# Relative attention on one core: content products in the ring and context banks, key pieces ahead of the tables, turning tables a sequence early

## The chip, the cores and the metric

One Trainium2 chip, one of its cores. The metric is the device time of one execution in microseconds, median of the runs. TensorE is called PE in the rows, VectorE DVE, ScalarE ACT, GpSimd POOL, and SyncE, which here only issues DMAs, SP.

## What is computed

A two-layer tower over 4 sequences of 1024 tokens with 64 features: a gated linear attention on tokens, then relative attention (the part that the change touches), a causal attention with a mixture of experts, a sparse cosine attention, and a second mixture. The relative attention, cut from the reference:

```python
q = (x @ Wq + bq).reshape(B, S, H, dh)          # H = 4 heads of dh = 16
k = (x @ Wk + bk).reshape(B, S, H, dh)
v = (x @ Wv + bv).reshape(B, S, H, dh)
p = (pe @ Wpos).reshape(S, H, dh)               # pe: sines and cosines of the positions
content_score = jnp.einsum('bshd,bthd->bhst', q + u_bias, k)
pos_score = rel_shift(jnp.einsum('bshd,thd->bhst', q + v_bias, p))
score = (content_score + pos_score) / np.sqrt(D)
attn = jax.nn.softmax(score, axis=-1)
return jnp.einsum('bhst,bthd->bshd', attn, v).reshape(B, S, D) @ Wout + bout
```

`rel_shift` pads a column in front and reads the scores again one row later, so that left of the diagonal a query meets the positions behind it, and right of it, one row later, those ahead.

## The kernel before

The four sequences run one after another; every stage of one sequence is a block of instruction lists, one for each engine, tied together by semaphores that are waited for by count. Stage B is the relative attention. It needs scores in single precision, which it gets by splitting operands into a high and a low part.

**The order in stage B.** `attend_steps` writes out the order that all engines follow. First, for each head hh, three products P (hh, 0), (hh, 1), (hh, 2), each 128 x 1024; after head 0 also V, the values of all tokens. Then 32 row tiles (8 in each head) of 128 queries by 1024 keys: S, the scores, F, the fixing product, and, behind them, T, the transposes of the softmax, and AV, the context products. In the text row tile n is S n and F n, counted from 0.

**PSUM.** Eight banks: two wide tiles S[0], S[1] of two banks each, a ring of two banks R[0], R[1], and two context banks C[0], C[1] (L282 to L284). The S and P steps take S[0] and S[1] in turn (`self.wide`, `self.turn`, `bank`), and `wait_wide` (L766) makes TensorE wait until the step before the last has been read. F and T steps take R[0] and R[1] in turn, AV steps C[0] and C[1]; V writes C[0].

**The opening of a head.** Products 0 and 1 (weights `posw`) are the query turned by position: VectorE multiplies them by the turning tables `turn_cos` and `turn_sin` (L1711, `prepare_b`), GpSimd adds the two (L971), ScalarE copies the sum in the rounded format (L1400, in the rows L1343, where every such copy stands), and GpSimd subtracts for the low part (L975); for head 0 VectorE adds and subtracts itself (L1714, L1725). Product 2 (weights `qkw`) is the content: queries and keys. ScalarE copies it (L1398), VectorE makes its low parts for queries and keys (L1718, L1720). `prep_dve` counts four of VectorE's operations in each head: two multiplications, two low parts. Before all that ScalarE writes the input twice (`fm`, L1381, and `ones_stack`, L1383), and VectorE splits it (L1697, L1700); `B_fm` counts these four.

**SP's queue.** It runs in this order: the turning tables (L855), two copies of keys, then for each head four copies of 256 KB (L870; two wait for ScalarE's copy of the turned product, one for the keys' low part, one for GpSimd's subtraction) and, after head 0's third, key pieces 0 to 2. After head 3 come the rope tables of the next stage, C, into the same two tiles (L887), and then pieces 3 to 31 (`content_of`, L860). Piece n holds the content keys near the diagonal that row tile n's F step needs (L1117, L1118); it lies in one of three buffers and waits until row tile n - 3 is fixed. When stage C has put out its result (`C_out`), the next sequence's x is loaded (L903).

**Row tiles.** VectorE puts F's result in place at the diagonal (L1737, L1740) and takes the maximum (L1593), ScalarE the exponential (L1356). S n waits until the exponential of tile n - 2 has read its bank. The first T needs four exponentials.

`keep_busy` (L1068) issues matmuls whose result nobody reads, into R[1]. `prepare_b` on TensorE is L1077 to L1083, V is L1021.

## Time and profile before

| | |
|---|---|
| median of 3 runs | 2116.76 us (2116.47 to 2118.14) |
| profiled execution, its own time | 2118.36 us |
| its span, first to last instruction | 2116.6 us |
| TensorE busy | 1615.6 us, 76% of the span |
| VectorE busy | 1563.5 us, 74% |
| ScalarE busy | 1176.3 us, 56% |
| GpSimd busy | 494.1 us, 23% |
| mean granted TensorE clock | 0.838 of full speed |
| DMA | 103.58 MB, 49 GB/s in the mean |

Stage B opens at about 94, 601, 1110 and 1615 us. The shares are means over stages with different limits, so they don't say what an opening is worth; the rows further down are from the openings. A row of the timeline gives start and duration of an instruction (or of several merged ones) and, in brackets, how long its engine stood idle before it and what ended that. A granted clock of 1.00 is TensorE's upper level, 2.4 GHz, and 0.50 the lower, 1.2 GHz.

### The profile page before, as it was taken

Reading aid. Unit: us, or ns where it says so; the run is one execution under the profiler, and the core shown is the slowest. Engines: PE = TensorE matmul, PEld = TensorE weight load, DVE = VectorE, ACT = ScalarE, POOL = GpSimd, SP = SyncE. Lnnn points to the kernel's source line nnn. Section 1 sums busy time; section 2 is a strip of 40 time slices with the busy share of each in tenths; the row PEclk is TensorE's granted clock in tenths of the full one; section 3 lists DMA queues with packets and bytes.
Section 4 is the critical chain, followed back from the end, with each engine's and each line's share of the span. In section 5 each row is a group of like instructions: output and inputs, shape, how many; then the busy total and the mean of one; then the engine's idle time right before and its main releaser. Section 6 shows DMA issues by size and latency. Waiting matters only on the chain. (4 is left out here: it accounts for less than half of the span.)

```text
span 2116.6 us, 22644 instructions
## 1 busy us (share of the span) xinstructions
PE 1615.6 (76%) x7488; PEld 1161.1 (55%) x7488; DVE 1563.5 (74%) x2684; ACT 1176.3 (56%) x2066; POOL 494.1 (23%) x366
## 2 busy tenths in 40 slices
PE   4579888874868978874787987887487897887078
PEld 2358656633547856651555875664255685665054
DVE  5279886787468977778656988778846798767864
ACT  3147464574636737456463755556654573745647
POOL 5220101510541000421082000050145101024107
PEclk9779888887978979877886997898787897988588
DMA  7340200020042010003005020001103302001000
GB/s 288 95 115 12 92 1 6 21 102 28 6 99 65 23 76 1 6 29 111 10 11 144 19 95 1 6 17 64 70 0 79 89 11 90 1 1 60 1 10 6
DMA packets 33849, 103.58 MB, mean 49 GB/s; under 512 B 9114, under 2 KB 17628, under 8 KB 30253
## 3 DMA queue, kind: packets, MB, share of 16 engines
q1 hardware_dynamic: 32672, 99.07, 15.2%
q10 hardware_dynamic: 1053, 3.01, 0.4%
q8 instruction: 59, 0.97, 0.2%
q14 instruction: 65, 0.53, 0.1%
HBM read 67.27 MB, written 9.31 MB: 36 GB/s over the span
## 5 line engine op out<-in xcount | busy, mean ns | idle before, releaser
L836 DVE TENSOR_TENSOR probsT<-ring,probsT 128x512 fp32r<-128x512 f32 (+3 forms) x512 | 323.0, 637 | 94.8 <-ACT probsT L830 93.9
L830 ACT ACTIVATE probsT<-ring 128x512 fp32r<-128x512 f32 (+3 forms) x512 | 284.4, 557 | 183.3 <-PE ring L805 181.8
L805 PE MATMUL ring<-columns_sb,probs 128*128 128x128 f32 x1856 | 316.1, 288 | 60.4 <-ACT probs L1512 31.6
L950 POOL TENSOR_TENSOR probsT<-probs,probsT 128x512 fp32r<-128x512 f32 x224 | 291.0, 1299 | 185.4 <-ACT probsT L1343 168.8
L805 PEld LDWEIGHTS ring<-columns_sb,probs 128*128 128x128 f32 x1856 | 233.3, 147 | 145.1 <-DVE probsT L836 49.9
L1356 ACT ACTIVATE probs<-scores,nmax 128x1024 f32<-128x1024 f32 (+7 forms) x256 | 236.6, 924 | 72.9 <-DVE nmax L1593 72.9
L1593 DVE TENSOR_REDUCE nmax<-scores 128x1 f32<-128x1024 f32 (+7 forms) x256 | 252.2, 987 | 12.6 <-PE scores L1169 7.0
L505 POOL TENSOR_TENSOR st<-st,exponents 128x8 f32<-128x8 f32 (+2 forms) x36 | 53.9, 1500 | 755.9 <-DVE st L1875 358.9
L818 PE MATMUL context<-probsT,v_pad 128*128 128x512 f32 x448 | 199.9, 447 | 0.0
L1343 ACT ACTIVATE probsT<-probs 128x512 fp32r<-128x512 f32 x224 | 141.5, 632 | 87.8 <-PE context L1213 51.1
L821 PE MATMUL context<-probsT,v_pad 128*128 128x512 f32 x448 | 171.8, 384 | 5.9 <-DVE probsT L836 5.9
L2111 DVE TENSOR_TENSOR probs<-probs,ring 128x512 f32<-128x512 f32 x128 | 87.1, 687 | 85.2 <-PE ring L1202 54.4
L1025 PE MATMUL scores<-rounded,region 128*128 128x512 f32 x320 | 139.1, 435 | 9.6 <-DVE probs L1920 5.8
L1026 PE MATMUL scores<-rounded,region 128*128 128x512 f32 x320 | 135.5, 423 | 0.0
L1209 PE MATMUL context<-probsT,region 128*128 128x512 f32 x224 | 103.5, 462 | 26.2 <-POOL probsT L950 25.2
L1494 ACT ACTIVATE unread<-probs,cut 128x1024 f16<-128x1024 f32 x76 | 86.3, 1137 | 32.3 <-DVE cut L2004 25.9
L1166 PE MATMUL scores<-q_late,q 128*128 128x512 f32 (+1 forms) x192 | 76.0, 456 | 33.9 <-ACT probs L1356 23.6
L821 PEld LDWEIGHTS context<-probsT,v_pad 128*128 128x128 f32 x448 | 87.4, 195 | 11.6 <-DVE probsT L836 11.4
L985 POOL MEMSET q_late<- 64x1024 f32 x4 | 3.8, 948 | 383.9 <-PE ring L1118 383.9
L1213 PE MATMUL context<-probsT,region 128*128 128x512 f32 x224 | 93.4, 417 | 0.0
L818 PEld LDWEIGHTS context<-probsT,v_pad 128*128 128x128 f32 x448 | 88.7, 198 | 1.8 <-ACT probsT L830 0.8
L1278 PE MATMUL scores<-exponents,cut 128*1 128x1 f32 x8 | 0.8, 164 | 113.3 <-DVE cut L2046 113.3
(403 smaller groups left out, 3695.2 us busy)
## 6 DMA issues: line engine op xcount, KB each, us to landing
region<-kept_m_hi SPq DMA_DIRECT2D x4, 2304.0 KB, 11.8
region<-kept_e_hi SPq DMA_DIRECT2D x4, 2048.0 KB, 9.4
region<-kept_m_lo SPq DMA_DIRECT2D x4, 1536.0 KB, 6.6
a_gate<-in_gateT SPq DMA_DIRECT2D x12, 512.0 KB, 3.5
halves<-in_gateT SPq DMA_DIRECT2D x12, 512.0 KB, 4.4
q_late<-q SPq DMA_DIRECT2D x16, 256.0 KB, 4.1
region<-kept_e_lo SPq DMA_DIRECT2D x4, 1024.0 KB, 4.8
region<-region SPq DMA_DIRECT2D x12, 256.0 KB, 4.5
```

Source lines behind the costliest of these rows:

```text
L805: ins = nc.tensor.transpose(R[k % 2][:, chunk(a)], probs[:, x % 2, a, chunk(j)], ident[:])
L818: nc.tensor.matmul(C[x % 2][:, w:HALF], values(x, j), probsT[:, 0, m % SPLIT, w:HALF], start=(x < 2 and j == 0), stop=False, skip_group_ch ...
L821: nc.tensor.matmul(C[x % 2][:, w:HALF], values(x, j), probsT[:, 1, m % SPLIT, w:HALF], start=False, stop=(x >= self.groups - 2 and j == last),
L830: nc.scalar.activation(probsT[:, 0, m % SPLIT, w:HALF], R[k % 2][:, w:HALF], ACT.Copy)\
L836: nc.vector.tensor_tensor(probsT[:, 1, m % SPLIT, w:HALF], R[k % 2][:, w:HALF], f(probsT[:, 0, m % SPLIT, w:HALF]), ALU.subtract).then_inc ...
L950: nc.gpsimd.tensor_tensor(probsT[:, 1, n % SPLIT, :], hidden[:, n % 3, :], f(probsT[:, 0, n % SPLIT, :]), ALU.subtract)\
L1025: mm(bank, hi, x_stack[:, half(j)], start=True, stop=False)
L1026: return mm(bank, lo, x_stack[:, half(j)], start=False, stop=True)
L1209: mm(C[j][:], weights[:, q, :], probsT[:, 0, m % SPLIT, :], start=(q == 0), stop=False, skip_group_check=True)
L1343: return fn(dst, src, ACT.Copy)
L1356: fn(probs[:, g % 2, a, 0:w], att.bank("S", x, 0)[:, 0:w], ACT.Exp, bias=nmax[:, x:x + 1], accum_out=rsum[:, x:x + 1])\
L1593: v.tensor_reduce(nmax[:, n:n + 1], att.bank("S", n, 0)[:, 0:width], X, ALU.max, negate=True)\
```

## The change

1. The ring's two banks and the context's two banks are each allocated as one wide tile, with R and C as halves of them. Product 2 of heads 0 and 2 goes to the ring's tile, of heads 1 and 3 to the context's, and no longer takes a turn in S (`self.wide`, `bank`). A new `wait_content` lets head 1's wait for the values' low parts and later ones for the head before the last. F of row tile 0 waits until head 2 is read, the first AV until head 3 is.
2. After F of row tiles 1 and 2 TensorE waits until head 3 is read and issues 8 and 2 matmuls into C[1] whose result nobody reads (`keep_context_busy`).
3. SP issues the rope tables behind piece 11, where they stood in front of piece 3.
4. The turning tables are loaded at the head of the block in the first sequence only; for the others SP issues them one sequence earlier, behind the load of x, counted on `rope_loaded`.
5. VectorE's second split of the input waits for its own first one alone, and TensorE for three counts of `B_fm` in place of four.

```diff
--- before.py
+++ after.py
@@ -280,8 +280,8 @@
 
 
         S = [ctx.enter_context(nc.psum_tensor(f"scores{i}", [P, T], F32)) for i in range(2)]
-        R = [ctx.enter_context(nc.psum_tensor(f"ring{i}", [P, HALF], F32)) for i in range(2)]
-        C = [ctx.enter_context(nc.psum_tensor(f"context{i}", [P, HALF], F32)) for i in range(2)]
+        ring_wide, context_wide = (ctx.enter_context(nc.psum_tensor(name, [P, T], F32)) for name in ("ring", "context"))
+        R, C = ([wide[:, j * HALF:(j + 1) * HALF] for j in range(2)] for wide in (ring_wide, context_wide))
 
         def f(ap):
 
@@ -716,6 +716,11 @@
                 mix_out(pe, range(NC))
 
 
+        def keep_context_busy(pe, times):
+
+            for k in range(times):
+                nc.tensor.matmul(C[1][:], posw_hi[:, 0, 0:P], k1[:, half(k % 2)], start=True, stop=True)
+
         def start_again(names):
 
             for name in names:
@@ -743,7 +748,7 @@
                 self.ring = [s for s in self.steps if s[0] in "TF"]
                 self.slot = {s: k for k, s in enumerate(self.ring)}
 
-                self.wide = [s for s in self.steps if s[0] in "SP"]
+                self.wide = [s for s in self.steps if s[0] in "SP" and (s[0], s[2]) != ("P", 2)]
                 self.turn = {s: k for k, s in enumerate(self.wide)}
 
             def s(self, what):
@@ -770,9 +775,18 @@
                     if kind == "S":
                         eng.wait_ge(self.s(self.scores_read), x + 1)
                     else:
-                        eng.wait_ge(self.s("prep_dve"), 4 * x + (1, 2, 4)[j])
+                        eng.wait_ge(self.s("prep_dve"), 4 * x + (1, 2)[j])
+
+            def wait_content(self, eng, hh):
+
+                if hh == 1:
+                    eng.wait_ge(self.s("v_lo"), H)
+                elif hh > 1:
+                    eng.wait_ge(self.s("prep_dve"), 4 * (hh - 1))
 
             def bank(self, *step):
+                if (step[0], step[2]) == ("P", 2):
+                    return (ring_wide, context_wide)[step[1] % 2]
                 return S[self.turn[step] % 2]
 
             def width(self, x, j):
@@ -784,7 +798,10 @@
                     if after_scores and (kind, x, j) == ("T", 0, 0):
                         after_scores()
                     if kind == "P":
-                        self.wait_wide(pe, self.turn[(kind, x, j)])
+                        if j == 2:
+                            self.wait_content(pe, x)
+                        else:
+                            self.wait_wide(pe, self.turn[(kind, x, j)])
                         prepare(x, j, self.bank(kind, x, j)).then_inc(self.s("prep"), 1)
                     elif kind == "S":
                         self.wait_wide(pe, self.turn[(kind, x, j)])
@@ -795,7 +812,12 @@
                         make_values()
                     elif kind == "F":
                         self.wait_slot(pe, self.slot[(kind, x, j)])
+                        if x == 0:
+                            pe.wait_ge(self.s("prep_dve"), 4 * (H - 1))
                         fix(x, R[self.slot[(kind, x, j)] % 2]).then_inc(self.s("scores"), 1)
+                        if x in (1, 2):
+                            pe.wait_ge(self.s("prep_dve"), 4 * H)
+                            keep_context_busy(pe, (8, 2)[x - 1])
                     elif kind == "T":
                         k, w = self.slot[(kind, x, j)], self.width(x, j)
                         self.wait_slot(pe, k)
@@ -811,6 +833,8 @@
                         last = 4 * (x % 2) + 3 if self.causal else NC - 1
                         if m == 0 and self.name == "D" and self.woven:
                             pe.wait_ge(sem("A_mix_copied"), 2)
+                        if m == 0 and self.name == "B":
+                            pe.wait_ge(self.s("prep_dve"), 4 * H)
                         if m == 0:
                             pe.wait_ge(self.s("v_hi"), 1 if self.name == "D" else H)
                             pe.wait_ge(self.s("v_lo"), 1 if self.name == "D" else H)
@@ -851,8 +875,13 @@
 
                 @block.sync
                 def _(sp):
-                    for dst, src in ((turn_cos, "rot_cos"), (turn_sin, "rot_sin")):
-                        sp.dma_start(dst[:], t[src]).then_inc(sem("rot_loaded"), 16)
+                    def load_tables(names, done):
+
+                        for dst, src in zip((turn_cos, turn_sin), names):
+                            sp.dma_start(dst[:], t[src]).then_inc(done, 16)
+
+                    if seq == 0:
+                        load_tables(("rot_cos", "rot_sin"), sem("rot_loaded"))
                     sp.wait_ge(sem("kept"), 80)
                     for dst, src in ((k2_more, k2), (k2_late_more, k2_late)):
                         sp.dma_start(f(dst[0:D]), f(src[0:D])).then_inc(sem("B_copied2"), 16)
@@ -882,11 +911,11 @@
                         sp.wait_ge(sem("B_prep_turn"), 2 * hh + 2)
                         copy(b_q2_late[hh][D:P, :], b_q2[hh][D:P, :])
 
-                    sp.wait_ge(sem("B_prep_dve"), 4 * H - 2)
-                    for dst, src in ((turn_cos, "rope_cos"), (turn_sin, "rope_sin")):
-                        sp.dma_start(dst[:], t[src]).then_inc(sem("rope_loaded"), 16)
                     for n in range(3, H * NC):
                         content_of(n)
+                        if n == NC + 3:
+                            sp.wait_ge(sem("B_prep_dve"), 4 * H - 2)
+                            load_tables(("rope_cos", "rope_sin"), sem("rope_loaded"))
                         if n == NC:
                             sp.dma_start(f(c_lo.rearrange("p k n -> p (k n)")), kept["qk_lo"]).then_inc(sem("C_loaded"), 16)
 
@@ -902,6 +931,7 @@
                         sp.wait_ge(sem("C_out"), 2)
                         sp.dma_start(fm2[0:D, :], t["xT"][seq + 1:seq + 2].rearrange("o d t -> (o d) t"))\
                           .then_inc(sem("x_loaded"), 16)
+                        load_tables(("rot_cos", "rot_sin"), sem("rope_loaded"))
 
                     sp.wait_ge(sem("M_down"), 2 * NQ)
                     sp.wait_ge(sem("M_by_token"), 1)
@@ -923,9 +953,10 @@
                         sp.wait_ge(sem("A_mix_copied"), 2)
                         sp.wait_ge(sem("E_down"), NG + 1)
                         bring_mix(sp)
-                    sp.wait_ge(sem("rot_loaded"), 32)
+                    if seq == 0:
+                        sp.wait_ge(sem("rot_loaded"), 32)
                     sp.wait_ge(sem("M_loaded"), 48)
-                    sp.wait_ge(sem("rope_loaded"), 32)
+                    sp.wait_ge(sem("rope_loaded"), 64 if more else 32)
                     sp.wait_ge(sem("C_loaded"), 16)
                     sp.wait_ge(sem("E_loaded"), 48)
                     if more:
@@ -1072,7 +1103,7 @@
 
                     turn(xn, sem("x_turned"))
                     keep_busy(7)
-                    pe.wait_ge(sem("B_fm"), 4)
+                    pe.wait_ge(sem("B_fm"), 3)
                     pe.wait_ge(sem("padded"), 1)
                     def prepare_b(hh, k, bank):
                         hi, lo = (qkw_hi, qkw_lo) if k == 2 else (posw_hi, posw_lo)
@@ -1694,9 +1725,7 @@
 
 
                     dve.wait_ge(sem("B_fm"), 1)
-                    x_hi = v.tensor_copy(b_stack[0:D, :], fm[0:D, :])
-                    x_hi.then_inc(sem("B_fm"), 1)
-                    dve.wait_ge(sem("B_fm"), 3)
+                    step(v.tensor_copy(b_stack[0:D, :], fm[0:D, :]))
                     v.tensor_tensor(b_stack[D:P, :], fm[0:D, :], f(b_stack[0:D, :]), ALU.subtract)\
                         .then_inc(sem("B_fm"), 1)
 
@@ -1705,7 +1734,7 @@
                         dve.wait_ge(sem("B_prep"), PREP * hh + k + 1)
                         if k < 2:
 
-                            if hh + k == 0:
+                            if seq + hh + k == 0:
                                 dve.wait_ge(sem("rot_loaded"), 32)
                             where = b_late_turn[hh] if k else b_q1_turn[hh]
                             v.tensor_tensor(where, bank[:], (turn_cos, turn_sin)[k][:], ALU.mult).then_inc(done, 1)
```

## Rows read from the trace of the kernel before

**Rows 1.** Windows: us; busy PE, PEld, DVE, ACT, POOL; clock, DMA share, GB/s

```profile
648.00:652.00 4.00, 3.08 (x12) 2.89 (x13) 1.82 (x3) 0.66 (x2) 0.00 (x0) 0.50 0.06 16
...
656.00:745.00 89.00, 87.03 (x561) 73.92 (x560) 84.65 (x139) 63.66 (x112) 1.90 (x2) 1.00 0.14 44
```

**Rows 2.** Waits of VectorE, 601 to 656 us: us in total, times, longest

```profile
DVE scores L1737 <- PE ring L1118: 6.2, 4, 2.7
```

**Rows 3.** TensorE's timeline, second sequence: start, us, instruction, [idle, ended by]

```profile
602.73 3.33 PE L1071 MATMUL ring<-k,posw_hi 128*128 128x512 f32 x7
...
618.00 0.80 PE L1081 MATMUL scores<-ones_stack,qkw_lo 128*128 128x512 f32 x1 [1.98 <-DVE q_turn L1711]
...
642.03 0.69 PE L1104 MATMUL scores<-k,q 128*128 128x384 f32 x1 [1.66 <-ACT probs L1356]
...
648.92 0.48 PE L1118 MATMUL ring<-region,q 128*128 128x130 f32 x1 [1.93 <-DMA region<-k]
```

**Rows 4.** SP's timeline: load of x, next issue; second opening's last issues

```profile
346.11 0.51 SPq L903 DMA_DIRECT2D fm<-in_xT  x1
409.01 0.34 SPq L469 DMA_DIRECT2D a_gate<-in_gateT  x1
...
640.70 0.57 SPq L870 DMA_DIRECT2D late_more<-q_last  x1
641.31 1.18 SPq L887 DMA_DIRECT2D turn_cos<-in_rope_cos  x1
...
643.72 11.75 SPq L866 DMA_DIRECT2D region<-k  x6
```

**Rows 5.** Timeline of GpSimd and ScalarE, second sequence: head 1's add, and the last head's copy

```profile
619.22 2.36 POOL L971 TENSOR_TENSOR late_turn<-q_turn,late_turn 128x1024 f32<-128x1024 f32 x1 [16.31 <-DVE late_turn L1711]
...
637.11 1.06 ACT L1343 ACTIVATE region<-cosb 128x1024 fp32r<-128x1024 f32 x1 [0.98 <-POOL cosb L971]
...
638.18 1.28 ACT L1356 ACT_TABLE_LOAD   x1
...
638.31 2.36 POOL L975 TENSOR_TENSOR region<-cosb,region 64x1024 fp32r<-64x1024 f32 x1 [1.23 <-ACT region L1343]
```

**Rows 6.** VectorE's timeline, second sequence

```profile
605.44 1.22 DVE L1700 TENSOR_TENSOR v_d<-fm,v_d 64x1024 fp32r<-64x1024 f32 x1 [0.41 <-ACT ones_stack L1383]
...
608.52 1.23 DVE L1711 TENSOR_TENSOR q_turn<-scores,turn_cos 128x1024 f32<-128x1024 f32 x1 [1.86 <-DMA turn_sin<-in_rot_sin]
...
621.24 1.27 DVE L1718 SCALAR_TENSOR_TENSOR q<-rounded,columns_sb,scores 64x1024 fp32r<-64x1024 f32 x1 [2.17 <-ACT rounded L1343]
```

**Rows 7.** Timelines of the first, third and fourth sequence

```profile
111.85 2.37 POOL L971 TENSOR_TENSOR late_turn<-q_turn,late_turn 128x1024 f32<-128x1024 f32 x1 [15.75 <-DVE late_turn L1711]
...
128.72 1.06 ACT L1343 ACTIVATE region<-cosb 128x1024 fp32r<-128x1024 f32 x1 [0.98 <-POOL cosb L971]
...
1117.04 1.22 DVE L1711 TENSOR_TENSOR q_turn<-scores,turn_cos 128x1024 f32<-128x1024 f32 x1 [1.28 <-PE scores L1082]
...
1127.75 2.36 POOL L971 TENSOR_TENSOR late_turn<-q_turn,late_turn 128x1024 f32<-128x1024 f32 x1 [15.74 <-DVE late_turn L1711]
...
1145.67 1.06 ACT L1343 ACTIVATE region<-cosb 128x1024 fp32r<-128x1024 f32 x1 [0.98 <-POOL cosb L971]
...
1623.36 1.23 DVE L1711 TENSOR_TENSOR q_turn<-scores,turn_cos 128x1024 f32<-128x1024 f32 x1 [2.46 <-DMA turn_sin<-in_rot_sin]
...
1634.06 2.36 POOL L971 TENSOR_TENSOR late_turn<-q_turn,late_turn 128x1024 f32<-128x1024 f32 x1 [16.91 <-DVE late_turn L1711]
...
1651.28 1.06 ACT L1343 ACTIVATE region<-cosb 128x1024 fp32r<-128x1024 f32 x1 [0.67 <-POOL cosb L971]
```

**Rows 8.** DMAs: landing of copies (KB, us) and of L866's pieces, and TensorE's wait

```profile
late_more<-q_last SPq DMA_DIRECT2D x4, 256.0 KB, 4.4
...
  PE ring L1118: 8.0, 4
...
DMA to landing us min/median/max: 1.7/1.8/5.5
```

## The prediction

> **What bounds the kernel now.** I read the page for the whole, then the windows, the waits and the timeline of the stretch that the diff touches: the opening of the relative attention (stage B), which runs once in each of the 4 sequences. The second sequence, 601 to 656 us, is worked here; the other three repeat it.
>
> First the windows [rows 1]. From the seventh row tile on stage B is a full loop: of 89 us VectorE is busy 84.65 and TensorE 87.03, at a granted clock of 1.00. A loop that is full moves as a block: if it starts earlier, it ends earlier by as much. Nothing of the loop is changed, so the question is when it starts. Just ahead of it, at 648 to 652 us, VectorE is busy for 1.82 of 4 us and the clock stands at 0.50.
>
> Second the waits [rows 2]: VectorE's largest wait in the opening is for the fixing product of a row tile (L1118), 6.2 us in 4 waits.
>
> Third the timeline, read backwards. The fixing product of row tile 3 starts at 648.92, after 1.93 us of idle that a DMA ended [rows 3]. That DMA is a piece of keys of 32 KB, issued at 643.72 behind the two rope tables of 512 KB each (641.31 the first) and behind four copies, the last at 640.70 [rows 4]. The first of those copies waits for ScalarE's copy of head 3's turned product, which ends at t = 637.11 + 1.06 = 638.17 [rows 5]. So two spans make the opening: up to t, and from t to the product, 648.92 - 638.17 = 10.75 us.
>
> Up to t four heads run one after another, each with three products (0, 1, 2) in two wide PSUM tiles. Product 2 of head 1 waits for the tile of product 0 (618.00, 1.98 us of idle for TensorE [rows 3]), and VectorE then waits 2.17 us for ScalarE's copy of it (621.24 [rows 6]).
>
> **Term a: up to t.** With product 2 in its own tile, it waits for the head before the last, which is long done; for head 1 it waits for the four low halves of the values, which stand ahead of head 1's first VectorE product, so it moves forward. Products 0 and 1 of the next head no longer wait for VectorE to finish with product 2. VectorE's gaps close. What is late next is GpSimd: in each head after the first it adds (2.36), ScalarE copies (1.06), and GpSimd subtracts (2.36) [rows 5], and the next head's add waits for that subtraction. Between copy and subtraction the rows leave 0.14 (638.17 to 638.31); with 0.03 and 0.06 for the other two hand-overs (estimates) a head takes 6.01, and from head 1's add to t it is 6.01 + 6.01 + 2.36 + 0.03 + 1.06 = 15.5 us. Before, this stretch took 638.17 - 619.22 = 18.95 here [rows 5]; in the first, third and fourth sequence (each end is the start of ScalarE's copy plus 1.06) 129.78 - 111.85 = 17.93, 1146.73 - 1127.75 = 18.98 and 1652.34 - 1634.06 = 18.28 [rows 7]. Gains: 2.4, 3.45, 3.5, 2.8.
>
> The start of that stretch moves too. VectorE's split waits 0.41 us for ScalarE's second write (605.44 [rows 6]); its own semaphore leaves some 0.05 (estimate), so 0.36. Then VectorE waits 1.86 us for the turning tables (608.52 [rows 6]), where the products alone would let it wait 1.28 (1117.04 [rows 7]): 0.58 more. In the fourth sequence it waits 2.46 (1623.36 [rows 7]): 1.18 more; in the third none. With the tables loaded a sequence ahead these go. In the first sequence they are loaded as before, and I count nothing. So 0, 0.94, 0.36, 1.54.
>
> a = 2.4 + 4.4 + 3.85 + 4.35 = 15.0 us. Bounds: each head now needs its products in time, and at the lower clock the first matmul of such a set took 0.80 us [rows 3]; if that costs 1 us per sequence, a is 11; if GpSimd's chain starts a little earlier still, 18.
>
> **Term b: from t to the product.** The pieces 3 to 11 now go ahead of the tables. The last copy is issued 2.5 us after t and lands 4.4 us later [rows 4, 8], at t + 6.9; the piece follows it. I take t + 7.4, against 10.75: 3.35 us. The landing times give the same: a piece takes 1.8 us in the median, 5.5 at worst [rows 8], and this one 648.92 - 643.72 = 5.2, so 3.4 too many. The wait stands in all four sequences (4 times, 8.0 us [rows 8]), so b = 4 x 3.35 = 13.4.
>
> The Trainium skill (DMA: Bandwidth & Descriptors, Anatomy of one DMA) gives the moving part of a DMA as its bytes over 436 GB/s, so the two tables would hold the queue for an estimated 2.4 us; b would be 9.6 by that and the time 2092.2. The 5.2 us here against 1.8 speak for more, and I stay with the rows.
>
> TensorE must be there as well. From t: ScalarE's table load 1.28 [rows 5], the first exponential, then row tile 2 at t + 2.6 (before, it waited for the same exponential, 642.03 [rows 3]). Row tiles 2 and 3 took from 642.03 to 648.92 - 1.93 = 646.99, 4.96 us, at the lower clock; with two filler products of 0.48 (3.33 / 7 [rows 3]) that is t + 8.5, at the higher clock about t + 5.6. The DMA's t + 7.4 lies between. So b has 3.85 per sequence as its best (the piece lands with the copy) and, with the eight fillers in front of row tile 2 delaying it by 0.8 more at the lower clock, t + 9.3 or 1.45 as its worst.
>
> **Costed at nothing.** The fillers (8 and 2 per sequence, behind row tiles 1 and 2): TensorE waits there for an exponential anyway; uncovered they cost the 0.96 and 0.8 just counted. The new waits on TensorE (head 2 read before row tile 0 is fixed, head 3 read before the fillers and before the first context product): row tiles 2 and 3 are queued behind them, but these need the first exponential, which comes after ScalarE has done with head 3; without that cover 0.5 us each (estimate). The rope tables, now behind piece 11, pass in front of piece 12, which is issued after row tile 9 and wanted three row tiles, over 9 us, later; the longest landing was 5.5 [rows 8]. They are read only in the next stage. The next turning tables follow the load of x (346.11) on SP's queue, which issues nothing more until 409.01 [rows 4]; the tiles they overwrite were last read before that. The wide tiles are the same banks under other names.
>
> **Sum.** a + b = 28.4 us. The profiled execution took 2118.36 (span 2116.6), 1.6 above the median of 2116.76, which is within the spread of the three runs; the saving is taken from the median: 2116.76 - 28.4 = 2088.4.
>
> **Rivals.**
> *The lower clock eats into b.* TensorE pauses between head 3 and row tile 2 as it does now; if it comes back at half clock, the product starts at t + 9.3: b = 5.8, gain 20.8, 2096.0. For it: 0.50 over 648 to 652 [rows 1]. Against: row tiles 0 and 1 and the fillers now run close together before it. The Trainium skill (TensorE: Matmul & The Clock Gate, A second HAM failure mode) has the same: a TensorE that idles briefly between groups of matmuls swings between its two clocks. 0.20.
> *The copies hold the piece, not the tables.* Then b is 0 and only a is left: 2101.8. For it: the four copies, 1 MB, are unchanged. Against: 5.2 us for a piece that follows 1 MB of tables. 0.06.
> *It doesn't do what it says.* The heads stay as far apart as before because ScalarE or GpSimd already set their pace, and only the entry moves, 2.8 us: 2114. Against: GpSimd's stretch of 18.95 holds only 15.5 of work. 0.04.
> *Slower: the lower clock lasts into the loop.* At half clock the loop's 87 us of matmuls in 89 [rows 1] take about twice as long, so each microsecond so run adds about one. From 7.1 us per sequence on (28.4 / 4) the change loses; with 12 it ends at 2116.76 - 28.4 + 48 = 2136. For it: products sent early leave longer pauses ahead of row tile 2. Against: the loop stands at 1.00 now, after an opening with longer waits. 0.05.
>
> **How the numbers follow.** The forecast, 2088.4, has 0.65. Its bounds: a 11 to 18 and b 5.8 to 15.4, so gains of 16.8 to 33.4, 2083 to 2100; with 1 to 2 us for the spread of runs 2081 to 2101, which takes in the first rival and leaves out the others, 0.15, and some of the tails. A run of this kernel tells 0.2%, 4.2 us, from no change. Faster: 0.65 + 0.20 + 0.06 = 0.91; within 0.2%: 0.04; slower: 0.05.
>
> **What would show it.** Term a: VectorE's wait of 2.17 before the second head's split gone or near 1, GpSimd's stretch from head 1's add to ScalarE's last copy near 15.5 in all four sequences, no wait on the turning tables after the first. Term b: the piece issued about 3 us after t, not 5.6, and the product of row tile 3 near t + 7.4; the wait that ends there says whether DMA or TensorE is last. Loop: 1.00, and as long as before. I am wrong if GpSimd's stretch stays at 18, if row tile 3 still waits over 9 us from t, or if the time saved at the loop's start is missing at its end.

## The result, and the profile after

| | us | ratio to before, 95% interval |
|---|---|---|
| before, 4 runs beside it | 2117.45 (2116.47 to 2121.15) | |
| after, 4 runs | 2081.93 (2076.89 to 2085.34) | 0.9827 (0.9804 to 0.9851) |
| after once more, 5 runs (run 9 below) | 2082.62 (2080.53 to 2085.02) | 0.9840 (0.9822 to 0.9857) |

The forecast was 2088.4 with 2081 to 2101. The first ratio puts the kernel after at 0.9827 x 2116.76 = 2080.1, just under the low end, the second at 2082.9: faster, as forecast, and by some 6 to 8 us more than the likeliest case said. The profiled execution of after took 2085.34 (span 2083.6), 33.0 below that of before, so traces account for 33.0 of the gain.

The windows of after, the stretch around row tile 3's fix and then 89 us of the loop (us; busy PE, PEld, DVE, ACT, POOL; clock, DMA share, GB/s), answer to [rows 1]:

```profile
635.50:639.50 4.00, 2.22 (x15) 1.75 (x14) 2.50 (x6) 1.19 (x3) 0.00 (x0) 1.00 0.10 25
642.60:731.60 89.00, 87.04 (x561) 73.90 (x560) 84.65 (x139) 64.07 (x112) 1.89 (x2) 1.00 0.17 55
```

The loop is what it was, 87.04 and 84.65 of 89 us at 1.00; it only starts earlier. What changed ahead of it is the clock: 1.00, where 0.50 stood. The waits of VectorE in the second opening (us in total, times, longest) answer to [rows 2] and to the waits in [rows 6]:

```profile
DVE scores L1766 <- PE ring L1149: 5.5, 2, 3.4
...
DVE q_turn L1740 <- PE scores L1113: 1.5, 1, 1.5
...
DVE q L1747 <- ACT rounded L1374: 0.3, 1, 0.3
```

The wait of 2.17 before the second head's low parts is down to 0.3, and no wait for the turning tables is left. VectorE still waits 5.5 us for the fixing products, now in two waits, for row tiles 2 and 3. The timeline of the same opening, all engines in order of time (start, us, engine, instruction, [idle, ended by]), answers to [rows 3 to 6]:

```profile
598.78 0.69 DVE L1728 CAST v_d<-fm 64x1024 fp32r<-64x1024 f32 x1 [5.34 <-ACT fm L1412]
...
602.21 1.23 DVE L1740 TENSOR_TENSOR q_turn<-scores,turn_cos 128x1024 f32<-128x1024 f32 x1 [1.49 <-PE scores L1113]
...
612.91 2.38 POOL L1002 TENSOR_TENSOR late_turn<-q_turn,late_turn 128x1024 f32<-128x1024 f32 x1 [15.57 <-DVE late_turn L1740]
...
625.80 0.30 DVE L1766 COPY_PREDICATED scores<-masks_sb,ring 128x129 f32<-128x129 int32 x1
...
627.26 1.06 ACT L1374 ACTIVATE region<-cosb 128x1024 fp32r<-128x1024 f32 x1 [4.19 <-POOL cosb L1002]
...
628.34 1.28 ACT L1387 ACT_TABLE_LOAD   x1
...
629.63 1.11 ACT L1387 ACTIVATE probs<-scores,nmax 128x1024 f32<-128x1024 f32 x1
...
630.89 0.44 PE L1135 MATMUL scores<-k,q 128*128 128x384 f32 x1 [2.92 <-ACT probs L1387]
...
631.49 10.60 SPq L895 DMA_DIRECT2D region<-k  x6
...
636.50 0.33 PE L1149 MATMUL ring<-region,q 128*128 128x130 f32 x1 [0.83 <-DMA region<-k]
...
644.77 0.30 DVE L1766 COPY_PREDICATED scores<-masks_sb,ring 128x129 f32<-128x129 int32 x1
```

Read it with five marks, which each opening of each kernel has: the split (598.78), head 1's add on GpSimd (612.91), t (627.26 + 1.06 = 628.32), VectorE's fix of row tile 3 (0.36 behind the start of TensorE's product at 636.50), and its fix of row tile 6 (644.77), from which the loop runs. The add lies 10.70 behind VectorE's first multiplication (602.21) in all kernels and sequences. So an opening is *entry* (598.78 to 602.21: 3.43) + 10.70 + *chain* (add to t: 15.41) + *t to tile 3* (8.54) + *tile 3 to 6* (7.91) = 45.99. The chains of the first, third and fourth sequence [rows 7] are 15.39, 15.38 and 15.38 now, and TensorE's wait for the piece [rows 8] is left in the first two sequences alone. The sums over the four sequences, read in the same way, with each profiled execution's rest (the loop's end to the next split, or to the program's end; the stretch ahead of the first split, 97 to 98 us and in run 2 93.7, stands in no column; run 5 is a single run):

| kernel | entry | chain | t to 3 | 3 to 6 | openings | loops | rest | median, us |
|---|---|---|---|---|---|---|---|---|
| before | 16.14 | 74.14 | 45.57 | 35.11 | 213.76 | 317.2 | 1488.0 | 2117.45 |
| after | 13.63 | 61.55 | 31.17 | 32.78 | 181.93 | 317.2 | 1487.2 | 2081.93 |
| 1: tables first | 13.42 | 61.59 | 45.51 | 35.12 | 198.43 | 317.2 | 1488.8 | 2103.60 |
| 2: content in scores | 14.01 | 73.83 | 35.46 | 35.17 | 201.27 | 317.2 | 1483.5 | 2099.72 |
| 3: no fillers | 13.60 | 61.63 | 30.94 | 33.69 | 182.63 | 317.1 | 1482.1 | 2081.72 |
| 4: turning tables late | 13.79 | 61.71 | 31.08 | 33.77 | 183.12 | 317.3 | 1485.1 | 2083.25 |
| 5: one table first | 13.72 | 61.56 | 39.34 | 34.65 | 192.06 | 317.2 | 1485.2 | 2094.30 |
| 6: pieces first | 13.18 | 61.72 | 27.07 | 32.24 | 176.99 | 317.2 | 1485.0 | 2078.27 |
| 7: sum by VectorE | 13.70 | 55.93 | 34.06 | 33.75 | 180.23 | 317.2 | 1485.6 | 2080.99 |
| 8: sum, pieces, order | 13.98 | 55.78 | 30.53 | 35.93 | 179.01 | 317.2 | 1484.9 | 2080.41 |
| 9: after again | 13.69 | 61.53 | 31.38 | 33.86 | 183.25 | 317.2 | 1485.7 | 2082.62 |
| 10: pieces, table load | 13.65 | 61.79 | 18.30 | 34.08 | 170.62 | 317.2 | 1484.6 | 2071.87 |
| 11: pieces, 18 fillers | 13.49 | 61.61 | 23.15 | 36.90 | 177.96 | 317.2 | 1485.5 | 2079.79 |
| 12: run 10, no fillers | 13.54 | 61.77 | 24.69 | 37.07 | 179.85 | 317.1 | 1482.3 | 2078.27 |

Of the 33.0 us, 213.76 - 181.93 = 31.8 lie in the openings; no run shows the other 1.2 to be the change's. The rest runs from 1482 to 1489 among executions whose code there is the same but for where tables are loaded, which is why the openings are compared and not only the times.

### The profile page after: what moved, and what is told of

Read it like the earlier page. It is cut to its first block and busy times, and to the rows that moved or that the text cites. A ratio compares the mean times of both kernels' runs of the same rounds, so it can differ in the third digit from the quotient of the medians.

```text
span 2083.6 us, 22722 instructions
## 1 busy us (share of the span) xinstructions
PE 1594.2 (77%) x7528; PEld 1146.9 (55%) x7528; DVE 1563.1 (75%) x2684; ACT 1175.9 (56%) x2066; POOL 494.7 (24%) x366
## 5 line engine op out<-in xcount | busy, mean ns | idle before, releaser
L1102 PE MATMUL ring<-k,posw_hi 128*128 128x512 f32 x224 | 86.6, 533 | 1.1 <-DVE work L1868 1.1
```

## The experiments

Theory 1: term a and term b hold, GpSimd's chain sets t, the tables' place sets when the piece lands, and what b missed is the clock behind row tile 3. The rivals: the copies or TensorE set row tile 3's product, or the surplus is the drift of the rest.

### Run 1: the rope tables in front of piece 3 again

```diff
+                    sp.wait_ge(sem("B_prep_dve"), 4 * H - 2)
+                    load_tables(("rope_cos", "rope_sin"), sem("rope_loaded"))
                     for n in range(3, H * NC):
                         content_of(n)
-                        if n == NC + 3: ...
```

> The kernel after, with the two rope tables back in front of the first key piece (piece 3); everything else stays. Theory 1 (the tables held the piece, and their removal is what term b gained): ScalarE's last copy comes as early as in the kernel after (head 1's add to t 15.4 us), but the fixing product of row tile 3 goes back from t + 7.1 to 8.1 to about t + 10.8 in every sequence, its wait ended by a DMA; the time is 11 to 17 us above the kernel after. Rival (the four copies or TensorE set that product, and the gain came from the higher clock that the fillers leave): the product stays at or below t + 8.5, and the time within 4 us of the kernel after.

Measured: 2103.60, ratio 0.9934 (0.9911 to 0.9958), 21.7 above after; openings +16.5. SP's and TensorE's timelines of run 1, second sequence:

```profile
634.80 1.18 SPq L881 DMA_DIRECT2D turn_cos<-in_rope_cos  x1
636.02 1.14 SPq L881 DMA_DIRECT2D turn_sin<-in_rope_sin  x1
637.21 12.62 SPq L895 DMA_DIRECT2D region<-k  x6
...
638.72 0.27 PE L1118 MATMUL ring<-k_late,q_late 128*128 128x130 f32 x1
643.17 0.47 PE L1148 MATMUL ring<-region,q 128*128 128x130 f32 x1 [4.18 <-DMA region<-k]
```

TensorE is ready and waits 4.18 us for the piece. It went into this wait at the upper clock (0.27 us for 130 columns) and came out of it at the lower (0.47), as the window behind it shows:

```profile
642.30:646.30 4.00, 3.13 (x12) 2.94 (x13) 1.87 (x4) 0.69 (x1) 0.00 (x0) 0.50 0.04 10
```

The chain stays at 15.4, but t to tile 3 is 45.51 again (45.57 before), and tile 3 to 6 is 35.12 again (35.11 before). So part 3 alone is all of b, and between these two executions it is 14.3 + 2.3 = 16.7 us, not 13.4. The openings fit the expected 11 to 17 us; the median, 21.7, lies above it, and where the other 5 us come from is not shown.

### Run 2: the content products in the wide tiles again

```diff
-                self.wide = [s for s in self.steps if s[0] in "SP" and (s[0], s[2]) != ("P", 2)]
+                self.wide = [s for s in self.steps if s[0] in "SP"]
...
-                        eng.wait_ge(self.s("prep_dve"), 4 * x + (1, 2)[j])
+                        eng.wait_ge(self.s("prep_dve"), 4 * x + (1, 2, 4)[j])
```

(and without `wait_content`, the fillers and the new waits: the kernel before with parts 3 to 5)

> The kernel before with parts 3 to 5 of the change alone: the content products go back into the two wide tiles of the scores, and the fillers and the new waits are gone. Theory 1 (the shared wide tiles kept GpSimd's chain apart): head 1's add to t goes back from 15.4 to 17.9 to 19.0 us in all four sequences, which is 12.2 us in sum, and with the fillers' clock another 0 to 4: the time is 12 to 17 us above the kernel after. Rival (the turning tables and the pieces, not the tiles, brought the stretch together): it stays near 15.4 and the time within 4 us of the kernel after.

Measured: 2099.72, ratio 0.9927 (0.9902 to 0.9952), 17.8 above after; openings +19.3. GpSimd's and ScalarE's timelines of run 2:

```profile
618.09 2.37 POOL L990 TENSOR_TENSOR cosb<-q_more_turn,cosb 128x1024 f32<-128x1024 f32 x1 [1.99 <-DVE cosb L1728]
...
625.49 2.37 POOL L990 TENSOR_TENSOR cosb<-q_more_turn,cosb 128x1024 f32<-128x1024 f32 x1 [1.43 <-DVE cosb L1728]
...
628.97 1.28 ACT L1375 ACT_TABLE_LOAD   x1
631.57 1.12 ACT L1375 ACTIVATE probs<-scores,nmax 128x1024 f32<-128x1024 f32 x1 [1.31 <-DVE nmax L1612]
```

GpSimd waits for VectorE's products again, and the chain costs 73.83 - 61.55 = 12.3 us more, as forecast (12.2). The other 7 were not in the expectation at this size: VectorE comes to row tile 0 only behind t, so the first exponential waits 1.31 us more behind its table load, and row tile 2 runs at the lower clock in all four sequences, row tile 3 still in the second and fourth. Part 1 thus moved row tiles 0 and 1 to the near side of t (VectorE fixes row tile 0 at 625.80 in after, 2.5 us before t; 0.7 behind it in before).

### Run 3: no fillers

```diff
-                        if x in (1, 2):
-                            pe.wait_ge(self.s("prep_dve"), 4 * H)
-                            keep_context_busy(pe, (8, 2)[x - 1])
```

> The kernel after without the ten filler products per sequence behind row tiles 1 and 2, and without the wait in front of them. Theory 1 (what the prediction missed of term b is the higher clock that the fillers leave behind row tile 3): the fixing products of row tiles 3 to 6 take 8.5 to 9.2 us again in place of 7.9, that of row tile 3 comes 0 to 1 us later, and the time is 2 to 6 us above the kernel after. Rival (the excess is a drift of the other stages, and the fillers do nothing): the opening is as in the kernel after to 0.2 us per sequence, and the time within 2 us of it or below.

Measured: 2081.72, ratio 0.9844 (0.9820 to 0.9868), and openings of 182.63, between the two of after (181.93 and 183.25). The expectation of theory 1 missed: the fillers are not what brought the surplus. Row tile 2 starts at the lower clock without them (TensorE's timeline of run 3, second sequence: its first matmul takes 0.69 for 384 columns, 0.44 in after),

```profile
629.29 0.69 PE L1132 MATMUL scores<-k,q 128*128 128x384 f32 x1 [5.96 <-ACT probs L1384]
```

but with them the clock falls inside row tile 2 all the same, and the two fillers behind it take 1.16 us at the lower clock: in the third and fourth sequence both kernels fix row tile 3 at t + 7.5 to 7.6.

### Run 4: the turning tables in their own sequence

```diff
-                    if seq == 0:
-                        load_tables(("rot_cos", "rot_sin"), sem("rot_loaded"))
+                    load_tables(("rot_cos", "rot_sin"), sem("rot_loaded"))
...
-                        load_tables(("rot_cos", "rot_sin"), sem("rope_loaded"))
```

> The kernel after with the turning tables loaded in each sequence's own turn, as before. By the prediction's entry gain: VectorE's wait in front of its first product with them comes back by 0.6 us in the second sequence and 1.2 in the fourth, the third keeps what it has, and the time is 1.8 us above the kernel after, less than a run of it can tell. Rival (the early load also frees the queue for what follows): the pieces land later too, and t to the fixing product of row tile 3 grows by over 0.5 us in the sequences after the first, for 4 us or more in sum.

Measured: 2083.25, ratio 0.9842 (0.9819 to 0.9866); entry 13.79 against 13.63. VectorE's timeline of run 4, second and fourth sequence:

```profile
601.64 1.23 DVE L1737 TENSOR_TENSOR q_turn<-scores,turn_cos 128x1024 f32<-128x1024 f32 x1 [1.37 <-PE scores L1110]
...
1598.24 1.22 DVE L1737 TENSOR_TENSOR q_turn<-scores,turn_cos 128x1024 f32<-128x1024 f32 x1 [1.67 <-DMA turn_sin<-in_rot_sin]
```

Only the fourth sequence waits for the table again, 0.4 us longer than after. The second table landed 5.9 and 6.3 us after its issue in these two sequences, against 6.9 and 7.5 in before; part 4 is worth what that landing happens to exceed. Neither theory's loss is seen at its full size: t to tile 3 is unchanged, so the rival falls, and the 1.8 us came to some 0.4. Why the table landed sooner than in before is not shown.

The third sequence of this run tells when the piece lands if TensorE is early. TensorE's timeline there:

```profile
1130.48 0.44 PE L1132 MATMUL scores<-k,q 128*128 128x384 f32 x1 [2.59 <-ACT probs L1384]
...
1135.05 0.33 PE L1146 MATMUL ring<-region,q 128*128 128x130 f32 x1 [1.36 <-DMA region<-k]
```

Here t is 1127.91 and the clock stayed up behind the pause of 2.59 us. TensorE was ready at t + 5.8 (forecast for the higher clock: t + 5.6), waited 1.36 us for the piece, and the product came at t + 7.14 (forecast by the DMA: t + 7.4).

### Run 5: one table in front of the piece

```diff
+                    sp.wait_ge(sem("B_prep_dve"), 4 * H - 2)
+                    sp.dma_start(turn_cos[:], t["rope_cos"]).then_inc(sem("rope_loaded"), 16)
                     for n in range(3, H * NC):
                         content_of(n)
                         if n == NC + 3:
-                            sp.wait_ge(sem("B_prep_dve"), 4 * H - 2)
-                            load_tables(("rope_cos", "rope_sin"), sem("rope_loaded"))
+                            sp.dma_start(turn_sin[:], t["rope_sin"]).then_inc(sem("rope_loaded"), 16)
```

> The kernel after with one of the two rope tables (the cosines, 512 KB) back in front of piece 3, the other behind piece 11. It prices a table in the piece's way. With two tables in front, VectorE's fix of row tile 3 came 10.9 to 12.0 us after t, with none 7.5 to 8.5. Theory 1 (the piece waits for the bytes that are moved ahead of it): one table costs half, 1.7 to 2.0 us, so the fix comes at t + 9.4 to 10.0, its product's wait ended by a DMA. Rival (a table moves at the rate of the Trainium skill, DMA: Bandwidth & Descriptors, Anatomy of one DMA, an estimated 1.2 us for 512 KB, so that the two tables cost more than their bytes): t + 8.7 to 9.0, most of the cost coming with the second table. Second rival (TensorE hides one table): t + 7.5 to 8.5, as in the kernel after.

Measured: 2094.30 in a single run; the fix of row tile 3 at t + 9.64, 10.45, 9.53 and 9.73, the wait ended by the piece in all four. TensorE's timeline of run 5, second sequence:

```profile
639.27 0.33 PE L1150 MATMUL ring<-region,q 128*128 128x130 f32 x1 [2.74 <-DMA region<-k]
```

(39.34 - 31.17) / 4 = 2.0 us for the first table, (45.51 - 39.34) / 4 = 1.5 for the second. Theory 1 said 1.7 to 2.0 and a fix at t + 9.4 to 10.0, which the second sequence passes by 0.45; both rivals (t + 9.0 at most) fall. An estimate by the Trainium skill (DMA: Bandwidth & Descriptors, Anatomy of one DMA), where a fit made on GpSimd's queue gives the data movement as the bytes over 436 GB/s, is 1.2 us for a table and 2.4 for both. On SP's queue here both together cost 3.6 us, and the rows decide.

### Run 6: pieces 3 and 4 ahead of head 3's copies

```diff
                     for hh in range(H):
+                        if hh == H - 1:
+                            content_of(3)
+                            content_of(4)
                         sp.wait_ge(sem("B_prep_act"), 2 * hh + 2)
...
-                    for n in range(3, H * NC):
+                    for n in range(5, H * NC):
```

> The kernel after with pieces 3 and 4 issued ahead of head 3's four copies too, so that neither tables nor copies stand in their way. Theory 1 (in the kernel after the copies were last only by a little: TensorE waited 0.83 us for the piece in the second sequence, nothing in the third and fourth): the product of row tile 3 comes 0.8 us sooner in the first two sequences and as before in the others, 1 to 2 us in all, which is within the scatter. Rival (the copies still set it everywhere): it comes at about t + 5.6 in all four, 1.5 to 2.5 us sooner each, 6 to 10 us in all.

Measured: 2078.27, ratio 0.9812 (0.9794 to 0.9831); the interval overlaps those of after. Row tile 3 is fixed at t + 4.58, 7.51, 7.50 and 7.48, in after at 7.63, 8.55, 7.50 and 7.50. The timeline of TensorE in the first sequence of after and then of run 6 shows the largest change:

```profile
133.93 0.47 PE L1149 MATMUL ring<-region,q 128*128 128x130 f32 x1 [2.77 <-DMA region<-k]
```

```profile
130.81 0.28 PE L1152 MATMUL ring<-region,q 128*128 128x130 f32 x1
```

In the third and fourth sequence theory 1 holds: TensorE was last. In the second the gain was 1.0 (0.8 expected). In the first it was far off (0.8 expected, 3.05 measured): there the copies were the last thing by 2.77 us, since no table load stands in front of the first exponential, and TensorE came to row tile 3 at the upper clock.

### Run 7: head 3's sum on VectorE

```diff
+                            if hh == H - 1 and k == 1:
+                                dve.wait_ge(done, 4 * hh + 2)
+                                v.tensor_tensor(b_late_turn[hh], b_q1_turn[hh], b_late_turn[hh], ALU.add)\
+                                    .then_inc(sem("B_last_turn"), 1)
```

(GpSimd leaves out this add; ScalarE and GpSimd wait for `B_last_turn`)

> The kernel after with the sum of head 3's turned product made by VectorE (1.22 us) in place of GpSimd (2.38 us), which does not wait for GpSimd's subtraction of head 2. Theory 1 (GpSimd's chain sets t, as term a said): t comes 2.5 to 2.9 us sooner after head 1's add, 12.5 to 12.9 in place of 15.4. The end moves less, since VectorE's fixes of row tiles 0 and 1 now stand 1.2 us later and the first exponential waits for them: the fix of row tile 6 comes 0 to 1 us sooner per sequence, 0 to 4 us in all. Rival (ScalarE's or VectorE's own work sets t): head 1's add to t stays above 14.5 and the time is the same or, by VectorE's 1.2 us, up to 5 us longer.

Measured: 2080.99, ratio 0.9825 (0.9809 to 0.9842). The chain falls to 13.94, so GpSimd did set t, but it gains 1.4 us per sequence and not 2.5 to 2.9. The timelines of VectorE and GpSimd in run 7 say why:

```profile
620.89 2.39 POOL L1009 TENSOR_TENSOR region<-cosb,region 64x1024 fp32r<-64x1024 f32 x1 [1.23 <-ACT region L1377]
...
621.67 2.70 DVE L1753 TENSOR_TENSOR cosb<-q_more_turn,cosb 128x1024 f32<-128x1024 f32 x1
```

The sum took 2.70 us on VectorE, where the same sum of head 0 takes 1.22 (after, 604.60). GpSimd's subtraction ran to 623.28, and 623.28 + 1.1 is where VectorE ended. As expected, little reached the loop: row tiles 0 and 1 are fixed later, and the openings gain 1.7 us.

### Run 8: head 3's sum on VectorE, pieces first, no fillers, and row tiles 0 and 1 fixed before head 3's low parts

```diff
+                    steps = list(AB.steps)
+                    last = steps.index(("P", H - 1, 2))
+                    steps.insert(steps.index(("F", 1, 0)), steps.pop(last))
+                    fixed_1 = steps.index(("F", 1, 0))
+                    steps[fixed_1 - 1:fixed_1 + 1] = steps[fixed_1 - 1:fixed_1 + 1][::-1]
```

(on VectorE; with the edits of runs 3, 6 and 7)

> The kernel after with head 3's sum on VectorE, pieces 3 and 4 ahead of head 3's copies, no filler products, and VectorE fixing row tiles 0 and 1 before head 3's two low parts, so that the first exponential follows the table load at once. Theory 1 (t, then ScalarE's table load and first exponential, then TensorE at the lower clock set the start of the loop): t at 12.5 to 12.9 after head 1's add, row tile 2's matmuls at t + 2.5, the fix of row tile 3 near t + 7.5, so that the fix of row tile 6 comes 2 to 3 us sooner per sequence than in the kernel after: 8 to 12 us in all, some 2070 to 2075. Rival (head 3's low parts and copies, now later, or the lower clock hold row tiles 3 to 6): the fix of row tile 6 gains under 1 us per sequence, and the time stays at 2078 to 2084.

Measured: 2080.41, ratio 0.9823 (0.9804 to 0.9841), no better than run 6. Theory 1 missed: t comes 1.4 us earlier and row tile 3 follows at t + 7.2 to 7.8, about as it said, but tile 3 to 6 takes 35.93. TensorE's timeline of run 8, second sequence:

```profile
626.21 0.69 PE L1138 MATMUL scores<-k,q 128*128 128x384 f32 x1 [4.70 <-ACT probs L1390]
...
632.25 0.80 PE L1138 MATMUL scores<-k,q 128*128 128x512 f32 x1 [0.87 <-ACT probs L1390]
```

After a pause of 4.70 us row tiles 2, 3 and 4 all run at the lower clock (0.80 for the first 512 columns of row tile 4, 0.44 in after). The clock took back what the earlier t gave, as the rival had it. Four edits stand in this run together, so it does not show which of them brought the pause; run 12 points to the missing fillers.

### Run 9: the kernel after again

(no edit)

> The kernel after, unchanged, to see what of its time is repeatable. Theory 1 (the openings hold the whole gain, the rest of a sequence drifts from run to run): from each sequence's split to the fix of row tile 6 the four sequences take 181.9 us in sum again, within 1.5, as against 213.8 before; the loop 79.3 each; the stretch from the loop to the next split differs from run to run by some us in either direction; median 2079 to 2084. Rival (part of the gain was a lucky clock in the profiled openings): the sum comes out 3 us or more higher.

Measured: openings 183.25 against 181.93, 2082.62. The one difference over 0.2 us is in the second sequence, where the clock fell once more behind row tile 3 (tile 3 to 6 took 8.99 in place of 7.90). So an opening repeats but for the clock's step, which is worth about 1.1 us.

### Run 10: pieces first, and ScalarE's table load early

```diff
                             copy(content_hi(hh), AB.bank("P", hh, k)[:]).then_inc(sem("B_prep_act"), 1)
+                            if hh == 1 and seq:
+                                fn(early_exp[:], parts[:, 1:2], ACT.Exp)
```

(with the edit of run 6)

> Pieces 3 and 4 ahead of head 3's copies (the kernel of the sixth run), and from the second sequence on one exponential of 128 elements on ScalarE behind head 1's content copy, where ScalarE waits anyway, so that its table load of 1.28 us no longer stands between t and the first exponential. In the first sequence, where no load stands there, the sixth run fixed row tile 3 at t + 4.6, in the others at t + 7.5. Theory 1 (after GpSimd's chain and the piece, the table load and the lower clock that TensorE falls to behind it set the start): the fix of row tile 3 comes at t + 4.6 to 6.2 in all sequences, 4 to 9 us in all below the sixth run, some 2069 to 2074. Rival (the lower clock comes whatever the pause): the 1.28 us per sequence alone at most, under 4 us, and row tiles 3 to 6 stay at t + 6.2 or later.

Measured: 2071.87 (2067.54 to 2072.15), ratio 0.9784 (0.9766 to 0.9802): below before and below both intervals of after. Row tile 3 is fixed at t + 4.56 to 4.58 in all four sequences; the openings are 42.4 to 42.8 each. ScalarE's and TensorE's timelines of run 10, second sequence:

```profile
608.56 1.28 ACT L1435 ACT_TABLE_LOAD   x1
609.85 0.20 ACT L1435 ACTIVATE early_exp<-columns_sb 128x1 f32<-128x1 f32 x1
...
622.87 1.06 ACT L1378 ACTIVATE region<-cosb 128x1024 fp32r<-128x1024 f32 x1 [4.16 <-POOL cosb L1006]
623.83 1.10 ACT L1391 ACTIVATE probs<-scores,nmax 128x1024 f32<-128x1024 f32 x1
...
625.08 0.44 PE L1139 MATMUL scores<-k,q 128*128 128x384 f32 x1 [1.49 <-ACT probs L1391]
...
628.10 0.28 PE L1153 MATMUL ring<-region,q 128*128 128x130 f32 x1
```

The load of 1.28 us is where ScalarE waited anyway, and the exponential follows the copy at once. It gives 2.9 us in each of the last three sequences (7.5 to 4.58), more than the load: row tile 2 starts 1.4 us earlier (t + 1.15 in place of 2.57), and the other 1.5 are the clock, which stays up, with a pause in front of row tile 2 of 1.49 in place of 2.92.

### Run 11: pieces first, 18 fillers behind row tile 1

```diff
-                        if x in (1, 2):
+                        if x == 1:
                             pe.wait_ge(self.s("prep_dve"), 4 * H)
-                            keep_context_busy(pe, (8, 2)[x - 1])
+                            keep_context_busy(pe, 18)
```

(with the edit of run 6)

> Pieces 3 and 4 ahead of head 3's copies, and 18 filler products behind row tile 1 in place of 8, none behind row tile 2: TensorE stays busy almost until row tile 2 may start. Theory 1 (the pause of 2.5 to 2.9 us in front of row tile 2 is what brings the lower clock at row tiles 2 and 3): these run at the upper clock, the fix of row tile 3 comes at t + 5 to 6 in the last three sequences instead of t + 7.5, that of row tile 6 at t + 13 to 14 instead of 15.4: 4 to 7 us in all below the sixth run. Rival (the clock falls whatever the fillers do, as the third run had it): t + 7.5 to 8.5 and no gain, or 1 to 3 us lost where the fillers are uncovered.

Measured: 2079.79, ratio 0.9826 (0.9805 to 0.9846), no gain on run 6. TensorE's timeline of run 11, second sequence, row tiles 2 and 4:

```profile
627.37 0.44 PE L1138 MATMUL scores<-k,q 128*128 128x384 f32 x1 [0.58 <-ACT probs L1390]
...
632.17 0.50 PE L1138 MATMUL scores<-k,q 128*128 128x512 f32 x1 [1.96 <-ACT probs L1390]
```

The mechanism is as theory 1 said: with a pause of 0.58 row tiles 2 and 3 run at the upper clock, and row tile 3 is fixed at t + 6.0 in the last three sequences. The price is not: row tile 4 then waits 1.96 us for an exponential, row tile 6 comes at t + 14.5, in the third sequence at 16.5, and in the first the fillers themselves are in the way (t + 5.14 in place of 4.58).

### Run 12: run 10 without the fillers

(the edits of runs 3 and 10)

> The kernel of the tenth run (pieces 3 and 4 ahead of head 3's copies, table load early) without the change's ten filler products. In the kernel after, taking them out cost nothing that the opening shows (182.6 us in sum against 181.9 and 183.3). Theory 1 (they earn nothing there because TensorE falls to the lower clock anyway behind a pause of 2.9 us; where the pause behind them is 1.5 us, as in the tenth run, they are what keeps the upper clock): without them row tile 2 starts at the lower clock, the fix of row tile 3 comes at t + 5.8 to 6.6 in place of 4.58, and the openings take 175 to 182 us in place of 170.6: 4 to 10 us longer. Rival (the fillers do nothing here either): t + 4.6 and the time within 3 us of the tenth run.

Measured: 2078.27 (2077.40 to 2079.32), ratio 0.9810 (0.9794 to 0.9827), 6.4 above run 10; the two ratios' intervals just touch, but the openings tell them apart, 179.85 against 170.62. The windows behind the start of row tile 2, second sequence, of run 10 and then of run 12:

```profile
624.00:628.00 4.00, 2.92 (x17) 2.58 (x17) 2.35 (x4) 2.23 (x4) 3.32 (x2) 1.00 0.79 166
628.00:632.00 4.00, 2.50 (x18) 2.17 (x17) 2.77 (x6) 2.41 (x4) 0.00 (x0) 1.00 0.55 128
```

```profile
624.00:628.00 4.00, 3.49 (x11) 3.20 (x12) 1.16 (x3) 1.66 (x4) 2.81 (x2) 0.50 0.87 196
628.00:632.00 4.00, 3.13 (x11) 2.47 (x10) 3.04 (x4) 1.57 (x3) 0.00 (x0) 0.50 0.41 88
```

The same ten fillers that do nothing in after hold the clock at 1.00 here: they are worth 9.2 us in the openings and some 6 in the medians once nothing else keeps TensorE waiting long behind them.

## Why the prediction came out as it did

**The loop moves as a block: right.** 79.3 us from row tile 6 to 31 in every sequence of every kernel here, before and after.

**Term a: right in size, with one part put down to the wrong edit.** The chain took 15.39, 15.41, 15.38 and 15.38 where 15.5 was forecast, and gained 12.6 (12.15 forecast); the entry gained 2.5 (2.84 forecast). Run 2 shows that the chain is part 1's, run 7 that GpSimd's own work sets t after. That the 2.84 would mostly be the early turning tables is not borne out: run 4 gives part 4 some 0.4 us, and where the tables are loaded late the entry keeps 2.35 of its gain; what gives it the rest stays open.

**Term b: the step that failed.** It was put at 4 x 3.35 = 13.4, at best 4 x 3.85 = 15.4; the openings gained 16.7 behind t, and run 1 shows that the tables' place is all of it. The mechanism was right and the size was not. The new position held: the product came at t + 7.1, 8.2, 7.2 and 7.2, in the mean the forecast 7.4. That TensorE comes within 0.1 us of the piece in the last two is chance; but run 4 shows the piece at t + 7.14 where TensorE was early, so the DMA's time was no luck. Two things were mis-sized. The old position, 10.75, was read in one sequence, the earliest of the four (t + 11.10, 10.75, 10.85 and 10.95); by VectorE's fixes all four gained 14.4 us up to row tile 3, 1.0 more. And the forecast ended at row tile 3: behind it another 35.11 - 32.78 = 2.3 us fell away, because TensorE no longer stands still so long for the piece, and the clock is at 1.00 (635.5 to 639.5) where it was 0.50 [rows 1]. In before it had fallen already in front of row tile 2 (0.69 us for 384 columns [rows 3]), and the wait stood behind that; that such a wait alone brings it down is seen in run 1. The lower clock stood in the prediction only as a loss of the change, not as a cost of the wait that the change removes. This part of the gain does not repeat in full: the same kernel in run 9 kept 35.11 - 33.86 = 1.3 us of it, which makes b 14.2 + 1.3 = 15.4, the forecast's best case. And the lower clock can still come: in the first sequence, with 2.77 us of wait for the piece, tile 3 to 6 took 9.07.

**The first rival (the lower clock eats into b)** was half there. In the last three sequences the clock fell in row tile 2 and TensorE reached the product at about t + 7, between the forecast's t + 5.6 and t + 8.5; that cost little against the piece's t + 7.1 to 8.2, but run 6 shows that it is what is late next. **The second (the copies hold the piece)** fell by run 1, though the copies do hold it behind the tables: 2.77 and 0.83 us in the first two sequences. **That it doesn't do what it says** and **slower** fell with the chain and the loop.

**The fillers at nothing:** right for this kernel (run 3), wrong as a rule (run 12). The new waits on TensorE, the rope tables ahead of piece 12 and the turning tables behind x left no trace that the marks show.

**The sum.** Forecast 28.4, openings 31.8 (30.5 in run 9), profiled executions 33.0, medians 35.5 in the first comparison; by the ratio of run 9 it is 0.016 x 2116.76 = 33.9. By the openings alone the time would be 2116.76 - 31.8 = 2085.0, inside the forecast's 2081 to 2101. So b's 2 to 3.3 us moved the time toward the low end, and what took it to 2080.1 in the first comparison are 5 us more, for which the forecast had only its 1 to 2 us for the spread of runs; the four runs of after alone spread over 8.5 us (2076.89 to 2085.34). What is beyond the 31.8 lies within the 7 us by which the rest differs among the profiled executions. Whether a part of it is the change's (before's 1488.0 is at the upper end of them) stays open.

## What to carry to other kernels

Where a small transfer is waited for, price each large one in front of it by moving it and reading the wait, and read the wait in all repetitions, not in one. Beside the wait count what TensorE does after it: a wait long enough to bring the lower clock is paid again in the matmuls behind it, and an edit that shortens a pause can give more than its own length (2.9 us for a table load of 1.28). When one bound goes, list what stands at the same place next (here GpSimd's chain, the copies, ScalarE's table load, the clock): the version that took out three of them, run 10, is the fastest here, 2071.87 us.

## What the runs showed of the hardware

VectorE's sum of two SBUF tiles took 2.70 and 2.80 us (runs 7 and 8, second sequence) while GpSimd was in a subtraction of 2.4, and ended 1.1 after it, against 1.22 alone; multiplications with one operand in PSUM are not stretched in the same openings. The Trainium skill (SBUF — State Buffer, SBUF: two separate sides) says it of the port pair that the two engines share: a VectorE operation with two SBUF inputs and a GpSimd operation that reads SBUF exclude each other for a whole instruction. Both runs agree.

The clock falls behind TensorE's pauses, and not behind each. In front of row tile 2 of the second sequence: after 1.49 us (run 10) it stood at 1.00, after 2.92 (after) it fell while row tile 2 ran, after 4.57 to 5.96 (runs 12, 8 and 3) row tile 2 began at 0.50. The length of the pause does not decide alone: in before row tile 2 began at the lower clock behind 1.66 us [rows 3], and in run 4's third sequence it ran at the upper one behind 2.59. How a pause of the same length ends can differ from one execution to the next: behind one of 1.5 us in front of row tile 5 the clock stayed at 1.00 in after and fell ahead of row tile 6 in run 9.
